# Feed-forward block: the turned gate biases and one of four integer conversions on GpSimd

## The chip, the cores and the metric

The program runs on one core of one Trainium2 chip. The metric is the device time of one execution in microseconds; the time before is the median of three runs. Engines are named as the profile names them: PE (TensorE) with its weight loads PEld, DVE (VectorE), ACT (ScalarE), POOL (GpSimd), and SP (SyncE), which here only issues DMAs.

## What is computed

Two decoder layers on `x` (16 batches, 128 rows, 128 columns): cross-attention with a geometric bias, a feed-forward block in 8-bit integers, an mLSTM-like attention whose gates have biases, and a mixture of 16 experts. The change touches the second, and the place where the gates' biases of the third are prepared:

```python
def quant_act_uint8(x):
    s = jnp.maximum(jnp.max(x), EPS) / 255.0
    q = jnp.clip(jnp.round(x / s), 0.0, 255.0) * s
    ...
def quant_linear(x, w, b):
    xq, s_in = quant_act_uint8(x)
    wq, s_w = quant_weight_int8_perchannel(w)
    bq = quant_bias_int32(b, s_in, s_w)
    return jnp.einsum('btd,fd->btf', xq, wq) + bq
...
x = x + _L0_ffn_ref(_layernorm(x))     # relu(quant_linear(x, w1, b1)), then quant_linear(h, w2, b2)
...
ig = x @ igate_kernel + igate_bias     # the gates of the block behind it
fg = x @ fgate_kernel + fgate_bias
```

The scale of an activation is the maximum over the whole tensor, so nothing of the second product can begin before every inner value is there.

## The kernel before

The kernel is written by hand, engine by engine. Each stage is a block; its engines run their own instruction lists and meet at a barrier at its end. Within a block, order comes from semaphores alone: `wait_ge` blocks an engine at that place of its list, and everything behind it.

The feed-forward block (`ffn_phase`) treats the 16 batches as four groups of four (`t` = 0 to 3, 512 columns each). After the layer norm, PE turns the groups, ACT and DVE make 8-bit integers of them (`xf`, `xq`), and PE multiplies with the first weights (L1970). ACT writes the 512 inner values per column as four chunks (`hid`, 128x512 each), and DVE takes each chunk's maximum (L1885). From the total maximum PE and DVE make the second scale (`scales(1)`: PE L1944, DVE L1849 to L1852).

Then the stretch of this change. For each group, the four chunks of `hid` are scaled and rounded by adding a large constant, 2 chunks by ACT (L1827) and 2 by DVE (`rounded(t)`, L1900) for groups 0 to 2, all four by ACT for group 3. DVE's `whole(t)` (L1906) takes the constant off, cuts at 255 and writes the group's 128x2048 values as bf16 integers (`hq`). PE multiplies them with the second weights (`second(t)`, L1980, into `psFY`), ACT scales and adds the bias (L1835), PE turns the result back (`turn_back(t)`, L1988, into `psFT`), DVE adds it to `x_sb` (`residual(t)`, L1912) and takes the layer norm's statistics (L1918). PE's order is second 0, second 1, back 0, second 2, back 1, second 3, back 2, back 3. DVE's order is rounded 0, whole 0, a chain of small operations on the output's scale (L1922 to L1872), rounded 1, whole 1, rounded 2, whole 2, whole 3, then residuals and statistics in turn.

POOL has a side task in this block: it sets `rowW` and `rowX`, and the tables `spread`, `coefT` and `desc` for later blocks, in L1784 to L1793, from the moment when the last `xq` is there. SP loads the gates' weights and biases at the block's head (L1774, L1775, semaphore `gate_in`) and then 16 transfers into `kS`. DVE splits the gates' weights in two parts (L1890, L1891) and turns the biases `gb` into `gb_turned` (L1893) while it waits for PE's product with the maxima.

Of the kernel before, what the change touches and what calls it, by code (L numbers as in the profile page):

```python
# [12 lines left out]
ALU = mybir.AluOpType  # L13
# [31 lines left out]
ROUND = 1.5 * 2.0 ** 23  # L45
# [1657 lines left out]
def wait_normalised(pe, steps, phase, t):  # L1703

    groups = B // 4 * (phase - 1) + t + 1
    pe.wait_ge(steps["dve_xn"], (4 - ACT_XN) * groups)
    pe.wait_ge(steps["act_xn"], ACT_XN * groups)
# [15 lines left out]
def ffn_phase(nc, T, sb, scope, x_sb, ctx_sb, ctxT2, ident, identb, bnst, mv, rstd, steps, later, ahead):  # L1723
# [3 lines left out]
    TG = 4  # L1727
    NT = B // TG
    BY_ACT = (2, 2, 2, FC)

    def sem(name):
        return scope.enter_context(nc.semaphore(name))
# [10 lines left out]
    hid = sb("hid", [P, NT, FC, TG * P], F32, scope)  # L1743
    hq = sb("hq", [P, NT, FC, TG * P], BF16, scope)
# [11 lines left out]
    psR = scope.enter_context(nc.psum_tensor("psFR", [P, P], F32))  # L1756

    y_ready = sem("ffn_y_ready")
    top_ready, top_psum, inv_ready, qT_psum, qT_ready, back_psum = (
        sem(n) for n in ("ffn_top_ready", "ffn_top_psum", "ffn_inv_ready", "ffn_qT_psum", "ffn_qT_ready",  # L1760
                         "ffn_back_psum"))
# [3 lines left out]
    hr_ready, hq_ready, y_psum, sc2_ready, y_done = (  # L1765
        sem(n) for n in ("ffn_hr_ready", "ffn_hq_ready", "ffn_y_psum", "ffn_sc2_ready", "ffn_y_done"))

    with nc.Block() as block:
        @block.sync
        def _(sp):  # L1770
            gk, gb, w_in = later["gk"], later["gb"], later["gate_in"]
            for k, name in enumerate(("L1_xattn_igate", "L1_xattn_fgate")):
                with nc.allow_non_contiguous_dma(reason="small gate weights, once"):
                    sp.dma_start(gk[:, :, k], T[name + "_kernel"].rearrange("(s p) h -> p s h", p=P)).then_inc(w_in, 16)  # L1774
                sp.dma_start(gb[:, k], T[name + "_bias"].rearrange("(o h) -> o h", o=1)  # L1775
                             .to_broadcast([P, H1])).then_inc(w_in, 16)
            for place, part in enumerate((0, 0, 1, 1)):
                stack_part(sp, ahead["kS"], ctxT2, place, part, ahead["kS_in"])

        @block.gpsimd  # L1780
        def _(pool):
            order = steps["pool"].on(pool)
            pool.wait_ge(xq_ready, NT)
            nc.gpsimd.memset(ahead["rowW"][:], -1.0).then_inc(ahead["rows_set"], 1)  # L1784
            nc.gpsimd.memset(ahead["rowX"][:], 1.0).then_inc(ahead["rows_set"], 1)
            spread, order_i = later["spread"], later["order_i"]
            order.add(nc.gpsimd.iota(order_i[:], pattern=[[-1, E1]], base=E1, channel_multiplier=0))
            order.add(nc.gpsimd.memset(spread[:], 0.0))
            order.add(nc.gpsimd.memset(later["coefT"][:], 0.0))
            order.sync()  # L1790
            nc.gpsimd.tensor_copy(later["desc"][:], order_i[:]).then_inc(later["moe_const"], 1)
            for part in range(NSPLIT):
                order.then(nc.gpsimd.affine_select(out=spread[:], in_=spread[:], compare_op=ALU.not_equal,  # L1793
                                                   fill=1.0, base=-E1 * part,
                                                   pattern=[[-2, EC], [-1, 2], [0, FX]], channel_multiplier=1))
            pool.sem_inc(later["moe_const"], 1)

        @block.scalar
        def _(act):
# [25 lines left out]
            for t in range(NT):  # L1825
                for c in range(BY_ACT[t]):
                    nc.scalar.activation(hid[:, t, c], hid[:, t, c], ACT.Identity, bias=round_[:, 0:1],  # L1827
# [15 lines left out]
        def _(dve):  # L1843
            v = nc.vector
            order = steps["dve"].on(dve)
            def scales(k):

                dve.wait_ge(top_psum, k + 1)
                order.then(v.tensor_reduce(topall[:, k:k + 1], psR[:], AX.X, ALU.max))  # L1849
                order.then(v.tensor_scalar(step[:, k:k + 1], topall[:, k:k + 1], Q_EPS, 1.0 / 255.0,  # L1850
                                           ALU.max, ALU.mult))
                order.then(v.reciprocal(inv[:, k:k + 1], step[:, k:k + 1]))  # L1852
                v.engine_nop().then_inc(inv_ready, 1)
# [29 lines left out]
            for n in range(NT * FC):  # L1883
# [6 lines left out]
            order.then(v.tensor_scalar(gk2[:, 0], flat_gk, W_UP, None, ALU.mult))  # L1890
            order.add(v.scalar_tensor_tensor(out=gk2[:, 1], in0=flat_gk, scalar=W_UP, in1=gk2[:, 0], op0=ALU.mult,  # L1891
                                             op1=ALU.subtract))
            order.add(v.tensor_copy(later["gb_turned"][:].rearrange("p k (r j) -> p k r j", r=2),  # L1893
                                    later["gb"][:].rearrange("p k (j r) -> p k r j", r=2)))
            scales(1)

            def rounded(t):

                for c in range(BY_ACT[t], FC):
                    order.add(v.tensor_scalar(hid[:, t, c], hid[:, t, c], inv[:, 1:2], ROUND, ALU.mult, ALU.add))  # L1900

            def whole(t):

                order.sync()
                dve.wait_ge(hr_ready, sum(BY_ACT[:t + 1]))
                v.tensor_scalar(hq[:, t], hid[:, t], ROUND, 255.0, ALU.subtract, ALU.min).then_inc(hq_ready, 1)  # L1906

            def residual(t):

# [9 lines left out]

            rounded(0)  # L1920
            whole(0)
            order.then(v.tensor_scalar(sc2[:, 0:1], ws[:, FC:], step[:, 1:2], None, ALU.mult))  # L1922
            order.then(v.tensor_copy(sc2[:, 1:2], b2[:]))
            quant_bias(sc2[:, 1:2], sc2[:, 0:1], rc1[:, 0:1])
            v.engine_nop().then_inc(sc2_ready, 1)
            for t in range(1, NT):
                rounded(t)
                whole(t)
# [8 lines left out]
        @block.tensor  # L1937
        def _(pe):
            mm_ = nc.tensor.matmul

            def widest(k):

                pe.wait_ge(top_ready, k + 1)
                mm_(psR[:], top[:, k:k + 1].to_broadcast([P, P]), ident[:], start=True,  # L1944
                    stop=True).then_inc(top_psum, 1)

            for k, q in enumerate((q1, q2)):
                pe.wait_ge(q_ready, k + 1)
                if k:
                    pe.wait_ge(qT_ready, k)  # L1950
                for c in range(FC):
                    mm = nc.tensor.transpose(psW[:, c, 0:P], q[:, c], identb[:])
                mm.then_inc(qT_psum, 1)
                if k == 0:
                    widest(0)
            for t in range(NT):
                wait_normalised(pe, steps, 1, t)
                if t >= 2:
                    pe.wait_ge(xf_ready, t - 1)
                for j in range(TG):  # L1960
                    mm = nc.tensor.transpose(psT[t % 2][:, j], xn[:, TG * t + j], ident[:])
                mm.then_inc(xT_psum, 1)
            pe.wait_ge(qT_ready, 2)
            for t in range(NT):
                pe.wait_ge(xq_ready, t + 1)
                for c in range(FC):
                    n = FC * t + c
                    if n >= 2:
                        pe.wait_ge(hid_ready, n - 1)
                    mm_(psH[n % 2][:], q1T[:, c], xq[:, TG * t:TG * t + TG], start=True,  # L1970
                        stop=True).then_inc(h_psum, 1)

            widest(1)

            def second(t):
                pe.wait_ge(hq_ready, t + 1)
                if t >= 2:
                    pe.wait_ge(y_ready, t - 1)
                for c in range(FC):
                    mm = mm_(psY[t % 2][:], q2T[:, c], hq[:, t, c], start=(c == 0), stop=(c == FC - 1))  # L1980
                mm.then_inc(y_psum, 1)

            def turn_back(t):
                pe.wait_ge(y_ready, t + 1)
                if t >= 2:
                    pe.wait_ge(y_done, t - 1)
                for j in range(TG):
                    mm = nc.tensor.transpose(psT[t % 2][:, j], xf[:, t % 2, j * P:(j + 1) * P], ident[:])  # L1988
                mm.then_inc(back_psum, 1)

            second(0)
            for t in range(1, NT):
                second(t)
                turn_back(t - 1)
            turn_back(NT - 1)
# [778 lines left out]
```

## Time and profile before

| | |
|---|---|
| median of three runs | 501.37 us (499.88 to 504.27) |
| profiled execution, its own time | 501.86 us |
| span of its trace | 500.0 us |
| busy: PE / DVE / ACT / POOL | 81% / 77% / 71% / 58% |
| mean granted TensorE clock | 0.853 of full |
| the feed-forward block | about 285 us to 325.6 us of the span |
| the four conversions L1906 | 4.8 us busy, between 310.95 us and 318.8 us |

The profile page gives each engine's busy time over the whole span, and that is an average over stages with different limits. A row of the timeline gives start, duration, engine, line, what is written from what, how many were merged, and in brackets how long the engine had been idle and who released it. Where several instructions are merged (x2, x4), the duration is from the start of the first to the end of the last.

### The profile page before, as it was taken

How to read it: one execution, taken by the hardware profiler on the slowest of the kernel's cores; microseconds unless marked ns; L12 is line 12 of the kernel's file. 1: busy time of each engine (PE TensorE's matmuls, PEld its weight loads, DVE VectorE, ACT ScalarE, POOL GpSimd, SP SyncE). 2: the span in 40 equal slices, each digit the busy share in tenths (PEclk: the TensorE clock that was granted, in tenths of full speed). 3: DMA queues.
4: the chain of work that ended last, by engine and by line, in shares of the span. 5: the costliest groups of instructions: out<-in, count | busy, mean ns of one | idle time of the engine just before them, and what ended most of it. 6: DMA issues, size and time to landing. Idle time of an engine off the chain costs nothing. (4 is left out here: it accounts for less than half of the span.)

```text
span 500.0 us, 14898 instructions
## 1 busy us (share of the span) xinstructions
PE 407.3 (81%) x5687; PEld 315.1 (63%) x5687; DVE 387.2 (77%) x931; ACT 353.8 (71%) x674; POOL 290.1 (58%) x337
## 2 busy tenths in 40 slices
PE   6677879999999999999998574670787139999996
PEld 5456758888888888888886431360565124666664
DVE  7896876888889888898888599965677677666665
ACT  3985867999898998999884477840999146645553
POOL 3656687577675877667442737033799411666652
PEclk9759999999999999999999955755555557999999
DMA  8402500000000000000000060022300000000000
GB/s 211 134 1 67 121 3 2 3 3 3 3 0 0 3 2 1 0 1 1 5 3 1 4 169 0 0 85 33 87 3 1 1 1 1 1 2 23 22 22 22
DMA packets 20463, 13.08 MB, mean 26 GB/s; under 512 B 10580, under 2 KB 17644, under 8 KB 20404
## 3 DMA queue, kind: packets, MB, share of 16 engines
q1 hardware_dynamic: 19384, 11.48, 9.0%
q0 software_dynamic: 464, 0.57, 0.6%
q8 instruction: 38, 0.62, 0.5%
q10 hardware_dynamic: 556, 0.23, 0.2%
q14 instruction: 21, 0.17, 0.1%
HBM read 6.64 MB, written 1.05 MB: 15 GB/s over the span
## 5 line engine op out<-in xcount | busy, mean ns | idle before, releaser
L1133 POOL TENSOR_TENSOR gprob<-gprob 128x512 f16<-128x512 f32 x64 | 76.3, 1208 | 54.8 <-ACT gprob L1436 54.5
L2501 POOL TENSOR_TENSOR inter<-inter 128x512 f16<-128x512 f32 x30 | 34.7, 1157 | 23.7 <-ACT inter L2553 23.7
L1436 ACT CAST gprob<-gprob 128x512 f16<-128x512 f32 x64 | 38.0, 617 | 14.0 <-DVE gprob L1523 14.0
L1523 DVE SCALAR_TENSOR_TENSOR gprob<-psG,prob 128x512 f32<-128x512 f32 x64 | 41.0, 683 | 6.2 <-issue 3.7
L1515 DVE TENSOR_REDUCE negmax<-aux 128x4 bf16<-128x512 f32 x64 | 41.6, 682 | 2.2 <-PE aux L1248 1.5
L2236 POOL TENSOR_TENSOR cmat<-cmat 128x512 f16<-128x512 f32 x32 | 35.8, 1157 | 9.7 <-ACT cmat L2320 9.7
L2546 ACT ACTIVATE act_g<-psEG 128x512 f32<-128x512 f32 x32 | 19.1, 597 | 30.7 <-PE psEU L2668 30.2
L2631 DVE TENSOR_TENSOR prod<-act_g,psEU 128x512 f32<-128x512 f32 x32 | 22.0, 687 | 23.4 <-ACT act_g L2546 23.3
L1417 ACT ACTIVATE qT<-aux,biasT 128x128 f32<-128x128 f32 x124 | 35.4, 373 | 5.0 <-PE aux L1225 5.0
L1460 ACT ACTIVATE prob<-psS 128x512 f32<-128x512 f32 x64 | 34.9, 602 | 4.6 <-PE psS L1266 4.5
L1293 PE MATMUL psV<-vx,gprob 128*128 128x65 f16 x768 | 34.1, 194 | 4.5 <-issue 2.0
L1258 PE MATMUL psS<-qT,kT 64*128 64x128 f32 x512 | 36.3, 281 | 0.0
L1293 PEld LDWEIGHTS psV<-vx,gprob 128*128 128x128 f16 x768 | 29.4, 98 | 10.3 <-issue 5.5
L1306 PE MATMUL aux<-woT,attT 128*128 128x128 f32 x256 | 32.7, 280 | 1.0 <-ACT attT L1430 1.0
L2349 DVE SCALAR_TENSOR_TENSOR cmat<-psMS,decay 128x512 f32<-128x512 f32 x32 | 20.6, 686 | 15.5 <-ACT decay L2315 15.5
L1258 PEld LDWEIGHTS psS<-qT,kT 64*128 64x128 f32 x512 | 31.1, 187 | 1.7
L1306 PEld LDWEIGHTS aux<-woT,attT 128*128 128x128 f32 x256 | 30.0, 192 | 1.3 <-ACT attT L1430 1.3
L2668 PE MATMUL psEG<-xTe,moe_w 128*128 128x512 f16 x108 | 30.5, 393 | 0.0
L2668 PE MATMUL psEU<-xTe,moe_w 128*128 128x512 f16 x108 | 30.5, 393 | 0.0
L1430 ACT COPY attT<-aux 128x512 f32<-128x512 f32 x32 | 18.7, 586 | 15.8 <-PE aux L1301 15.8
L1532 DVE TENSOR_TENSOR att<-psV,rsum 128x256 f32<-128x256 f32 x64 | 27.1, 424 | 3.3
L2675 PEld LDWEIGHTS psEY<-moe_w,inter 128*128 128x128 f16 x384 | 23.8, 98 | 6.9 <-DVE inter L2643 0.7
(368 smaller groups left out, 1181.3 us busy)
## 6 DMA issues: line engine op xcount, KB each, us to landing
kS<-ctxT SPq DMA_DIRECT2D x16, 128.0 KB, 2.6
qS<-qT SPq DMA_DIRECT2D x24, 64.0 KB, 2.2
out_dram<-x_sb SPq DMA_DIRECT2D x4, 256.0 KB, 2.3
raw<-in_L_xattn_Wq_dram SPq DMA_DIRECT2D x1, 512.0 KB, 10.6
raw<-in_L_xattn_Wk_dram SPq DMA_DIRECT2D x1, 512.0 KB, 8.7
raw<-in_L_xattn_Wv_dram SPq DMA_DIRECT2D x1, 512.0 KB, 6.8
raw<-in_L_xattn_Wo_dram SPq DMA_DIRECT2D x1, 512.0 KB, 6.2
w<-in_L_ffn_w_dram SPq DMA_DIRECT2D x2, 256.0 KB, 3.0
```

What stands on the lines that cost most here:

```text
L1133: nc.gpsimd.tensor_tensor(side(gprob2[:, pair, 1], z), side(gprob[:, pair], z), side(gprob2[:, pair, 0], z), ALU.subtract).then_inc(gplo_r ...
L1258: mm_(psS[odd][:, j], kT[rows_of(h), par, h // 2], qT[rows_of(h), par, h // 2], start=(j == 0), stop=False, skip_group_check=True)
L1293: mm = mm_(v[:, j * (DK + 1):(j + 1) * (DK + 1)], gprob2[:, u // 2, p_part, HG * (u % 2) + j], vx2[:, par, v_part, h], start=(j == 0 and p ...
L1306: mm = mm_(into, attT[:, c], woT[:, c], start=(c == 0), stop=(c == CH - 1))
L1417: ins = nc.scalar.activation(qT[:, par, c], frm[:, j], ACT.Identity, bias=biasT[:, c:c + 1])
L1436: nc.scalar.copy(side(gprob2[:, pair, 0], z), side(gprob[:, pair], z)).then_inc(gphi_ready, 1)
L1460: nc.scalar.activation(prob[:, u // 2, HG * (u % 2):HG * (u % 2) + HG], psS[u % 2][:], ACT.Exp, scale=DK ** -0.5 / W_UP ** 2).then_inc(pro ...
L1515: v.tensor_reduce(negmax[:, u], psM[u // 2][u % 2][:], AX.X, ALU.max, negate=True).then_inc(negmax_ready, 1)
L1523: v.scalar_tensor_tensor(out=side(gprob[:, pair], z), in0=psG[z][:], scalar=1e-6 * G_UP, in1=side(prob[:, pair], z), op0=ALU.max, op1=ALU. ...
L2236: nc.gpsimd.tensor_tensor(cmat2[:, b % 3, 1, g], cmat[:, b % 2, g], cmat2[:, b % 3, 0, g], ALU.subtract).then_inc(clo_ready, 1)
L2501: nc.gpsimd.tensor_tensor(inter2[:, ring, 1], inter[:, ring], inter2[:, ring, 0], ALU.subtract).then_inc(lo_ready, 1)
L2668: mm = mm_(banks[bank][:], w2[:, kind, w_part, e], xT2[:, x_part, TG * t:TG * t + TG], start=(w_part + x_part == 0), stop=(w_part == 1))
```

## The change

POOL gets a copy at the head of its list in the block, behind a wait for the four small loads: the turn of `gb` into `gb_turned`, which DVE no longer does. POOL gets, at the end of its list, the conversion of group 1 (`BY_POOL = 1`): it waits for a new semaphore that DVE raises with an empty instruction in the place of its own `whole(1)`, and raises another for which PE's `second(1)` waits. The counts of the other waits are adapted. All sizes and all other work are the same.

```diff
@@ pool
             order = steps["pool"].on(pool)
+            pool.wait_ge(later["gate_in"], 16 * 4)
+            order.add(nc.gpsimd.tensor_copy(later["gb_turned"][:].rearrange("p k (r j) -> p k r j", r=2),
+                                            later["gb"][:].rearrange("p k (j r) -> p k r j", r=2)))
             pool.wait_ge(xq_ready, NT)
...
             pool.sem_inc(later["moe_const"], 1)
+            pool.wait_ge(rounded_ready, 1)
+            nc.gpsimd.tensor_scalar(hq[:, BY_POOL], hid[:, BY_POOL], ROUND, 255.0, ALU.subtract,
+                                    ALU.min).then_inc(pool_hq_ready, 1)
@@ vector
-            order.add(v.tensor_copy(later["gb_turned"][:].rearrange("p k (r j) -> p k r j", r=2),
-                                    later["gb"][:].rearrange("p k (j r) -> p k r j", r=2)))
             scales(1)
...
                 order.sync()
                 dve.wait_ge(hr_ready, sum(BY_ACT[:t + 1]))
-                v.tensor_scalar(hq[:, t], hid[:, t], ROUND, 255.0, ALU.subtract, ALU.min).then_inc(hq_ready, 1)
+                if t == BY_POOL:
+                    v.engine_nop().then_inc(rounded_ready, 1)
+                else:
+                    v.tensor_scalar(hq[:, t], hid[:, t], ROUND, 255.0, ALU.subtract, ALU.min).then_inc(hq_ready, 1)
@@ tensor
-                pe.wait_ge(hq_ready, t + 1)
+                if t == BY_POOL:
+                    pe.wait_ge(pool_hq_ready, 1)
+                else:
+                    pe.wait_ge(hq_ready, t + 1 if t < BY_POOL else t)
```

DVE's list from the last maximum to the second scale and the first conversion, before (`topall`, `step` and `inv` are the scale):

```order
L1887 TENSOR_REDUCE top<-hmax 128x1
L1890 TENSOR_SCALAR gk<-gk 128x48
L1891 SCALAR_TENSOR_TENSOR gk<-gk 128x48
L1893 COPY gb_turned<-gb 128x16
L1849 TENSOR_REDUCE topall<-psFR 128x1
```

From the end of the scale's chain to the first residual, before:

```order
L1925 ISA
L1900 TENSOR_SCALAR hid<-hid,inv 128x512 x2
L1906 TENSOR_SCALAR hq<-hid 128x2048
L1900 TENSOR_SCALAR hid<-hid,inv 128x512 x2
L1906 TENSOR_SCALAR hq<-hid 128x2048 x2
L1912 TENSOR_TENSOR x_sb<-x_sb,psFT 128x512
```

And the same piece of the change, with its own line numbers (L1913 is the empty instruction):

```order
L1934 ISA
L1906 TENSOR_SCALAR hid<-hid,inv 128x512 x2
L1913 ISA
L1906 TENSOR_SCALAR hid<-hid,inv 128x512 x2
L1915 TENSOR_SCALAR hq<-hid 128x2048 x2
L1921 TENSOR_TENSOR x_sb<-x_sb,psFT 128x512
```

The conversion of group 1 is gone from DVE's list, and the copy L1893 as well; the rounding of group 2 now stands right behind that of group 1. On POOL the whole list of the block is now the following, with the change's line numbers:

```order
L1786 COPY gb_turned<-gb 128x16
L1789 MEMSET rowW 128x4608
L1790 MEMSET rowX 128x4608
L1792 IOTA order_i 128x16
L1793 MEMSET spread 128x1024
L1794 MEMSET coefT 128x2048
L1796 CAST desc<-order_i 128x16
L1798 AFFINE_SELECT spread<-spread 128x1024 x3
L1803 TENSOR_SCALAR hq<-hid 128x2048
```

Its first and its last row are new; the others kept their order.

## Rows read from the trace of the kernel before

**Rows 1.** Windows: stretch, busy us and count by engine, clock, DMA.

```profile
311.00:318.50 7.50, 4.70 (x13) 1.98 (x14) 7.18 (x15) 6.93 (x10) 0.00 (x0) 0.50 0.00 0
318.50:325.60 7.10, 3.73 (x20) 2.08 (x18) 6.96 (x33) 4.82 (x6) 0.00 (x0) 0.94 0.00 0
```

**Rows 2.** Timeline of DVE from the biases' copy to the last residual.

```profile
307.54 1.13 DVE L1893 COPY gb_turned<-gb 128x16 f32<-128x16 f32 x1
308.57 0.28 DVE L1849 TENSOR_REDUCE topall<-psFR 128x1 f32<-128x128 f32 x1
...
309.28 1.34 DVE L1900 TENSOR_SCALAR hid<-hid,inv 128x512 f32<-128x512 f32 x2
310.95 1.23 DVE L1906 TENSOR_SCALAR hq<-hid 128x2048 bf16<-128x2048 f32 x1 [0.34 <-ACT hid L1827]
...
314.40 1.23 DVE L1906 TENSOR_SCALAR hq<-hid 128x2048 bf16<-128x2048 f32 x1
315.55 0.88 DVE L1900 TENSOR_SCALAR hid<-hid,inv 128x512 f32<-128x512 f32 x2
316.46 2.36 DVE L1906 TENSOR_SCALAR hq<-hid 128x2048 bf16<-128x2048 f32 x2
318.74 0.68 DVE L1912 TENSOR_TENSOR x_sb<-x_sb,psFT 128x512 f32<-128x512 f32 x1
...
323.32 0.67 DVE L1912 TENSOR_TENSOR x_sb<-x_sb,psFT 128x512 f32<-128x512 f32 x1
```

**Rows 3.** Timeline of PE and ACT, same stretch.

```profile
307.30 0.79 PE L1944 MATMUL psFR<-ident,top 128*128 128x128 f32 x2 [1.79 <-DVE top L1887]
...
315.69 1.89 PE L1980 MATMUL psFY<-hq,q2T 128*128 128x512 bf16 x4 [1.56 <-DVE hq L1906]
317.37 1.06 PE L1988 MATMUL psFT<-ident,xf 128*128 128x128 f32 x4
318.22 1.62 PE L1980 MATMUL psFY<-hq,q2T 128*128 128x512 bf16 x4
319.68 0.60 PE L1988 MATMUL psFT<-ident,xf 128*128 128x128 f32 x4
320.11 1.03 PE L1980 MATMUL psFY<-hq,q2T 128*128 128x512 bf16 x4
...
322.01 0.66 PE L1988 MATMUL psFT<-ident,xf 128*128 128x128 f32 x4 [0.43 <-ACT xf L1835]
```

**Rows 4.** ACT's rounding of its ten chunks, timeline.

```profile
309.33 7.16 ACT L1827 ACTIVATE hid<-hid,round_,inv 128x512 f32<-128x512 f32 x10 [3.00 <-DVEq L1853]
```

**Rows 5.** POOL's last affine selects; L1900 alone: min/median/max ns, starts.

```profile
307.47 2.47 POOL L1793 TENSOR_SCALAR_AFFINE_SELECT spread<-spread 128x1024 bf16<-128x1024 bf16 x2
...
308.78 1.16 POOL L1793 TENSOR_SCALAR_AFFINE_SELECT spread<-spread 128x1024 bf16<-128x1024 bf16 x1
...
L1900 DVE TENSOR_SCALAR hid<-hid,inv x6: 469/481/947, 309.3 to 315.9; 128x512 f32<-128x512 f32 x6
```

**Rows 6.** Lines of POOL alone: min/median/max ns, first and last start.

```profile
L1207 POOL CAST v<-ctx_sb x1: 2112/2112/2112, 278.3 to 278.3; 128x2048 f16<-128x2048 f32 x1
...
L1163 POOL TENSOR_SCALAR turns<-arg x14: 617/617/618, 67.6 to 244.1; 128x512 f32<-128x512 f32 x14
...
L1150 POOL TENSOR_SCALAR arg<-place_now x56: 447/447/449, 45.2 to 224.9; 128x128 f32<-128x128 f32 x56
```

**Rows 7.** Head of the block: SP, DVE and POOL, and DMA issue to landing.

```profile
286.49 0.49 SPq L1775 DMA_DIRECT2D gb<-_L_xattn_fgate_bias_dram  x1
...
gb<-_L_xattn_fgate_bias_dram SPq DMA_DIRECT2D x1, 4.0 KB, 2.6
...
288.38 2.39 DVE L1690 TENSOR_SCALAR xn<-x_sb,mv,rstd 128x128 f32<-128x128 f32 x9
290.69 0.42 DVE L1876 TENSOR_SCALAR xf<-xf 128x512 f32<-128x512 f32 x1
...
306.02 0.20 POOL L1791 CAST desc<-order_i 128x16 f32<-128x16 int32 x1
```

More of the change, by code:

```diff
@@ L1729, in ffn_phase @@
     BY_ACT = (2, 2, 2, FC)
+    BY_POOL = 1
     def sem(name):
@@ L1758, in ffn_phase @@
     y_ready = sem("ffn_y_ready")
+    rounded_ready, pool_hq_ready = sem("ffn_rounded_ready"), sem("ffn_pool_hq_ready")
     top_ready, top_psum, inv_ready, qT_psum, qT_ready, back_psum = (
```

## The prediction

> **What bounds the kernel now.** I read the page first and then only the stretch of the change. On the page no engine is at its limit, so the question is who is late in the feed-forward block. The windows over its last part show it: from 311.0 to 318.5 us DVE is busy 7.18 of 7.50 us, from 318.5 to 325.6 us 6.96 of 7.10 us, while POOL does nothing in either [rows 1]. The timeline of DVE says the same instruction by instruction: from the first rounding at 309.28 us to the last residual at 323.32 us it has one idle time worth a name, 0.34 us [rows 2]. So DVE bounds the stretch, and moving 1.23 us off it looks like a gain. But the moved piece also stands on PE's path: PE starts the second product of group 1 at 315.69 us, when the conversion L1906 ends (314.40 + 1.23 = 315.63), after 1.56 us of idleness [rows 2, 3]. From there PE runs almost without a gap through turn back 0, second 2, back 1, second 3 and back 2 [rows 3]. So two chains lie side by side, DVE's own and PE's, and a piece that leaves the first can make the second late. Everything behind the block starts from `x_sb` and its statistics behind a barrier, so what is gained or lost at the last residual is carried to the end; I find no wait there that would swallow it.
>
> **The biases' copy, taken off DVE.** It lasts 1.13 us for 16 elements per partition [rows 2], which is not work. POOL's affine selects run beside it: the last two start at 307.47 and 308.78 and take 1.16 us each, so the first of them ends at 308.63, and the copy at 308.67 [rows 2, 5]. The first L1900 behind the scale repeats it: 947 ns against a median of 481, ending at 309.28 + 0.95 = 310.23, which is 0.29 after the last affine select ends (308.78 + 1.16 = 309.94) [rows 2, 5]. Such a DVE instruction stands while POOL has one under way. Without the copy DVE waits only for PE's product of the maxima, 307.30 + 0.79 = 308.09 [rows 3], plus some 0.06 us: `topall` starts at 308.15 instead of 308.57, 0.42 us earlier, and the first L1900 at 308.86. That is still behind 308.78, so it runs into the last affine select and ends at 310.23 as before, the second at 310.62. ACT, released 0.42 us earlier, has its two chunks at 308.91 + 2 x 0.72 = 310.35 [rows 4]. Conversion 0 then starts at about 310.67 instead of 310.95. Of 0.42 us, 0.28 us are left.
>
> **The same copy, put on POOL.** The last bias load is issued at 286.49 and lands 2.6 us later, at 289.1 us [rows 7]. The copy should cost about the 0.20 us of the cast of 16 elements. It falls among nine instructions L1690 of DVE (288.38 to 290.77), behind which DVE takes up `xf` at once [rows 7], so POOL may stop DVE for its length. Between 0 and 0.2 us, I take 0.15, on the path. POOL's next work waits for `xq` and moves with it.
>
> **The conversion, moved to POOL.** The empty instruction costs DVE next to nothing. It goes out when rounding 1 is done, where conversion 1 started: 314.40 - 0.28 = 314.12, and POOL is free. POOL's price for it isn't in the trace. Nearest is the cast of 128x2048 from f32 to a 16-bit type: 2.11 us. The tensor-scalar form at 512 columns takes 617 ns, which with the cast's slope of some 0.95 ns per element gives 617 + 1536 x 0.95 = 2.08 us. From above: L1150 takes 447 ns for 128 elements; if all but some 0.17 us of that were per element, 2.2 ns each, it would be 4.7 us [rows 6]. From below, no less than DVE's 1.23 us. I take 2.1 us, by the row with the same shape. Then the blocking: DVE's next two instructions, the rounding of group 2 (0.88 us), are already queued behind the empty one and start within some 0.03 us; POOL's start needs some 0.08 us. By what stood in the paragraph on the copy, one of the two must wait. I take it that both roundings go first: POOL works from 315.05 to 317.15 us, and PE starts second 1 at 317.2 instead of 315.69: 1.5 us later. Meanwhile DVE stands until 317.15, then does conversions 2 and 3 in 2.36 us, to 319.5.
>
> The Trainium skill, "SBUF — State Buffer", section "Who interferes with whom", says that a tensor-scalar or copy of DVE in a two-port mode and any GpSimd instruction exclude each other for their whole length, whoever starts first. The two stretched instructions of this trace agree (1132 ns for 16 elements, 947 against 481 ns). By the rule the loss is the forecast's; without it, the second rival's.
>
> **The sum.** PE: second 1 holds it 1.68 us (315.69 to 317.37), so back 0 starts at 318.9 instead of 317.37 and ends at about 319.85, since the clock rises from half to full at about 319.6: four turns take 1.06 us before and 0.60 after [rows 3]. Residual 0 starts at 319.9 instead of 318.74: 1.15 us late. DVE goes from residual 0 to residual 3 in 4.58 us [rows 2], so residual 3 would start at 324.5. PE can follow at the full clock: second 2, back 1, second 3 and back 2 end near 323.0, back 3 behind ACT near 324.1. So DVE carries its 1.15 us, and with 0.15 for the copy on POOL the block ends 1.3 us later. Against the profiled execution: span 500.0 + 1.3 = 501.3, its own time 501.86 + 1.3 = 503.2. The median of the runs is 0.49 below that execution's time, so 501.37 + 1.3 = 502.7 us.
>
> **The rivals.**
> - *No blocking at the conversion* (the empty instruction lets POOL in beside DVE): POOL from 314.2 to 316.3, second 1 at 316.38 (+0.7), back 0 from 318.07 to 319.13, residual 0 at 319.2, +0.45, with PE's later steps adding little; with 0.15 about +0.6: 502.0 us. For it: only part of DVE's instructions here has been seen stopped. Against: L1900 itself was one.
> - *The clock.* PE is idle before 317.2 instead of before 315.69. Rows show half clock to 319.6 with PE busy from 315.69, and full clock behind it (second at 1.03 us, against 1.68 to the next start). If it rises only later, two seconds cost some 0.65 more each and two turns some 0.46 each, 2.2 us; back 3 then ends at about 326.5 and residual 3 starts 3.2 us late: 501.37 + 3.25 + 0.15 = 504.8 us.
> - *POOL's arithmetic is slow*, 4.7 us, by the row from above: second 1 is 2.6 us later than in the forecast, the rest shifts: +3.9, 505.3 us.
> - *The other side, faster.* If POOL ends by 315.6, so in 1.4 us from 314.2, PE loses nothing. At DVE's own 1.23 us unblocked, second 1 starts 0.15 us earlier, back 0 at 317.2 and ends at 318.25; residual 0 at 318.3 is then held by PE, and the gain is 0.45 less 0.15: 501.1 us. DVE's whole 1.5 us can't be had, since residual 0 waits for PE. Against it: 2112 ns for the cast.
>
> **How the numbers follow.** Forecast (1.0 to 1.7 us lost) 0.45; no blocking 0.18; clock 0.14; slow POOL 0.13; faster 0.06; 0.04 for what I don't see. The likeliest gives 502.7 us. The medians scatter too: three runs of before lie 4.4 us apart, so I reach 0.9 us below the faster rival and 0.3 above the dearest: 500.2 to 505.6. One per cent, 5.0 us, is about what a measurement can tell from no change. No case alone reaches it; a late clock and a slow POOL together would (about +6), or a slow POOL with scatter: slower 0.06. For faster only scatter speaks: 0.03. Within 1%: 0.91.
>
> **What would show it.** Right: the conversion on POOL takes about 2.1 us; one of the roundings of group 2 or conversion 2 lasts longer than its 0.48 or 1.23 us by what POOL's takes; PE's second 1 starts near 317.2 and names POOL as releaser; the first L1900 behind the scale still ends near 310.2. Wrong: POOL's instruction under 1.5 us, a residual 0 before 318.7, or two roundings and conversion 2 at their old durations inside POOL's span. A shift outside 289 to 326 us would be a cause I don't have.

## Result: slower, and the profile after

The changed kernel takes 506.9 us (median of ten runs, 505.26 to 509.55) against 501.25 us before (ten runs, 499.22 to 504.27). The ratio is 1.0125, 95% interval 1.0107 to 1.0143. The forecast was 502.7 us in a range of 500.2 to 505.6, within 1% by a chance of 0.91: the time lies outside the range and the loss is over 1%.

| | before | after |
|---|---|---|
| profiled execution, its own time | 501.86 us | 507.87 us |
| span | 500.0 us | 506.1 us |
| mean granted TensorE clock | 0.853 | 0.848 |
| feed-forward block, its first DVE row to the first one behind its barrier | 40.74 us | 47.10 us |

The last line is the useful one. It is the time from DVE's first instruction of the block (the fill of `round_`) to its first one behind the barrier (`mv<-bnst`), 285.14 to 325.88 us before and 285.93 to 333.03 us after. Runs differ by a microsecond or more outside the block, so the experiments below are compared by it too. It grew by 6.4 us, against 6.1 us of the whole span and 5.65 us between the medians: the whole loss is in it. Ahead of the block the profiled run is 0.8 us later and behind it 1.1 us shorter, and neither part holds a changed instruction.

Windows of the changed kernel (stretch, busy us of PE, PEld, DVE, ACT, POOL, clock, DMA), which answer to [rows 1]:

```profile
311.00:318.50 7.50, 1.89 (x4) 0.44 (x4) 7.17 (x14) 6.52 (x10) 3.48 (x1) 0.50 0.00 0
318.50:330.00 11.50, 6.97 (x28) 3.95 (x28) 10.52 (x16) 3.23 (x4) 3.85 (x1) 0.63 0.00 0
```

DVE looks as busy as before, 7.17 of 7.50 us. PE fell from 4.70 to 1.89 us in the first stretch. Busy time of DVE is misleading here, as its timeline shows (it answers to [rows 2]; start, duration, engine, line, what is written from what):

```profile
308.93 0.29 DVE L1857 TENSOR_REDUCE topall<-psFR 128x1 f32<-128x128 f32 x1 [0.51 <-PE psFR L1953]
...
309.65 1.77 DVE L1906 TENSOR_SCALAR hid<-hid,inv 128x512 f32<-128x512 f32 x2
311.45 1.23 DVE L1915 TENSOR_SCALAR hq<-hid 128x2048 bf16<-128x2048 f32 x1
...
314.00 8.63 DVE L1906 TENSOR_SCALAR hid<-hid,inv 128x512 f32<-128x512 f32 x4
...
322.67 2.36 DVE L1915 TENSOR_SCALAR hq<-hid 128x2048 bf16<-128x2048 f32 x2
325.19 0.69 DVE L1921 TENSOR_TENSOR x_sb<-x_sb,psFT 128x512 f32<-128x512 f32 x1 [0.16 <-PE psFT L2000]
...
327.46 0.69 DVE L1921 TENSOR_TENSOR x_sb<-x_sb,psFT 128x512 f32<-128x512 f32 x1 [0.68 <-PE psFT L2000]
...
330.47 0.67 DVE L1921 TENSOR_TENSOR x_sb<-x_sb,psFT 128x512 f32<-128x512 f32 x1
```

Four roundings take 8.63 us instead of 1.76. Taken one by one, three of them are usual and the last lasts 7.31 us:

```profile
315.32 7.31 DVE L1906 TENSOR_SCALAR hid<-hid,inv 128x512 f32<-128x512 f32 x1
```

POOL and PE in the same stretch, which answer to [rows 3, 5]:

```profile
309.59 1.16 POOL L1798 TENSOR_SCALAR_AFFINE_SELECT spread<-spread 128x1024 bf16<-128x1024 bf16 x1
...
315.02 7.33 POOL L1803 TENSOR_SCALAR hq<-hid 128x2048 bf16<-128x2048 f32 x1 [4.27 <-DVEq L1913]
...
308.10 0.80 PE L1953 MATMUL psFR<-ident,top 128*128 128x128 f32 x2 [1.80 <-DVE top L1895]
...
322.40 1.89 PE L1992 MATMUL psFY<-hq,q2T 128*128 128x512 bf16 x4 [7.78 <-POOL hq L1803]
324.09 1.06 PE L2000 MATMUL psFT<-ident,xf 128*128 128x128 f32 x4
324.94 1.91 PE L1992 MATMUL psFY<-hq,q2T 128*128 128x512 bf16 x4
326.65 0.78 PE L2000 MATMUL psFT<-ident,xf 128*128 128x128 f32 x4
```

POOL's conversion takes 7.33 us, from 315.02 to 322.35. PE has waited 7.78 us for it when second 1 starts at 322.40, and DVE's last rounding ends 0.28 us behind it, at 322.63. One number was wrong by a factor of 3.5 (2.1 us forecast). The question for the experiments is why: is the operation slow by itself (theory S), or is a 2.1 us pass stretched by DVE (theory L)? And is the copy innocent?

### The profile page after: what moved, and what is told of

It reads as the page before. It is cut to its first block and busy times, and to the rows that moved or that the text cites. A ratio compares the mean times of both kernels' runs of the same rounds, so it can differ in the third digit from the quotient of the medians.

```text
span 506.1 us, 14899 instructions
## 1 busy us (share of the span) xinstructions
PE 407.5 (81%) x5687; PEld 316.0 (62%) x5687; DVE 393.4 (78%) x929; ACT 353.9 (70%) x674; POOL 298.5 (59%) x339
```

## Experiments

Each is the change or the kernel before with one edit. "Block" is the stretch defined above.

**The copy alone.** The kernel before, with the copy at POOL's head and all conversions on DVE. Theory A says that the conversion is the whole loss, theory B that the copy at POOL's head has a part in it.

```diff
             order = steps["pool"].on(pool)
+            pool.wait_ge(later["gate_in"], 16 * 4)
+            order.add(nc.gpsimd.tensor_copy(later["gb_turned"]...))
...
-            order.add(v.tensor_copy(later["gb_turned"]...))      # DVE, before scales(1)
             scales(1)
```

> Only the turn of the gates' biases moves to GpSimd's head; all four conversions stay on DVE. Theory A (the loss is the conversion): no more than 0.3 us either way against 501.25; in the trace topall starts 0.4 us earlier after the product of the maxima, the first L1900 behind the scale is still stretched by the last affine select, and the nine normalisations of DVE keep their 2.4 us beside POOL's 0.2 us copy. Theory B (the copy at POOL's head holds up DVE or what comes behind it, and that is part of the 5.6 us): over 1 us slower.

Measured: 499.97 us against 500.57, ratio 0.9985 (0.9962 to 1.0008); the block takes 40.58 us instead of 40.74. POOL's copy and DVE's normalisations in that kernel:

```profile
289.81 0.34 POOL L1784 COPY gb_turned<-gb 128x16 f32<-128x16 f32 x1 [4.78 <-DMA gb<-_L_xattn_fgate_bias_dram]
...
L1690 DVE TENSOR_SCALAR xn<-x_sb,mv,rstd x12: 337/343/348, 287.3 to 291.0; 128x128 f32<-128x128 f32 x12
...
309.47 1.75 DVE L1901 TENSOR_SCALAR hid<-hid,inv 128x512 f32<-128x512 f32 x2
311.26 1.23 DVE L1907 TENSOR_SCALAR hq<-hid 128x2048 bf16<-128x2048 f32 x1
```

The twelve normalisations last as long as before to within 2 ns (337 to 346 ns there), and the copy itself 0.34 us. The time can't be told from no change; theory B is out. The gain on DVE's side is as small as forecast: from PE's start on the product of the maxima (307.92) to conversion 0 (311.26) it is 3.34 us, against 310.95 - 307.30 = 3.65 before, so 0.31 us of the copy's 1.13 come back. The block as a whole is 0.16 us shorter.

**The conversion alone.** The change, with the copy back on DVE.

```diff
-            pool.wait_ge(later["gate_in"], 16 * 4)
-            order.add(nc.gpsimd.tensor_copy(later["gb_turned"]...))
+            order.add(v.tensor_copy(later["gb_turned"]...))      # DVE, before scales(1)
```

> Only the conversion of group 1 moves to GpSimd; DVE keeps the copy. Theory A: the whole loss, 506.5 to 507.5 us, POOL's conversion again near 7.3 us. Theory B: clearly less than the loss of both, under 505.5.

Measured: 506.6 us, ratio 1.0129 (1.0101 to 1.0157), block 47.15 us. POOL's pass again, and PE's turn back 1:

```profile
313.99 7.32 POOL L1800 TENSOR_SCALAR hq<-hid 128x2048 bf16<-128x2048 f32 x1 [4.57 <-DVEq L1912]
...
325.55 0.60 PE L1999 MATMUL psFT<-ident,xf 128*128 128x128 f32 x4
```

The conversion is the whole loss: theory A.

**DVE stands aside.** The change, but DVE waits for POOL's conversion by semaphore, before its first rounding of group 2.

```diff
             for t in range(1, NT):
+                if t == BY_POOL + 1:
+                    dve.wait_ge(pool_hq_ready, 1)
                 rounded(t)
```

> The change, but DVE waits by semaphore for POOL's conversion before it rounds group 2, so that POOL runs quite alone. Theory S: POOL's pass stays at 7.3 us, PE's second 1 starts as late after it, and the time is 0 to 0.6 us above the change's 506.9, since both roundings of group 2 now stand behind the pass. Theory L: the pass shrinks to 2 to 3 us and the time falls to 502 to 503.

Measured: 506.41 us, ratio 1.011 (1.0088 to 1.0131), block 46.93 us. DVE and POOL:

```profile
314.13 7.08 POOL L1803 TENSOR_SCALAR hq<-hid 128x2048 bf16<-128x2048 f32 x1 [4.27 <-DVEq L1913]
...
321.25 0.88 DVE L1906 TENSOR_SCALAR hid<-hid,inv 128x512 f32<-128x512 f32 x2 [7.26 <-POOL hq L1803]
```

Alone, the pass still takes 7.08 us. So the overlap with DVE adds 0.25 us to it (7.33 against 7.08) and is not the reason: theory L falls. I had expected the time to be at or above the change's; it is 0.5 us lower, within the scatter, and the block is 0.17 us shorter, which the shorter pass covers.

**Another pair of operations.** The change, with the same integers made in another way: times 1, plus minus ROUND. The cut at 255 is left out; a rounded value is at most 255 here, as the scale is the maximum over 255.

```diff
-            nc.gpsimd.tensor_scalar(hq[:, BY_POOL], hid[:, BY_POOL], ROUND, 255.0, ALU.subtract,
-                                    ALU.min).then_inc(pool_hq_ready, 1)
+            nc.gpsimd.tensor_scalar(hq[:, BY_POOL], hid[:, BY_POOL], 1.0, -ROUND, ALU.mult,
+                                    ALU.add).then_inc(pool_hq_ready, 1)
```

> The change with another pair of operations in POOL's conversion: times 1, plus minus ROUND (the cut at 255 is left out; rounded values are at most 255, so the integers are the same). Theory S (the pair subtract and min is slow on POOL, 3.6 ns per element): the pass takes about 2.4 us, as the mult-add rows (617 ns for 512) would give, one DVE instruction is stretched by it, second 1 starts 1.5 to 2 us later than before, and the time is that of the forecast, 502.3 to 503.2 us. Theory L (any pass of this size takes 7 us there, as DVE's instructions stretch it): 7.3 us and 506 to 507.5.

Measured: 501.26 us against 500.57, ratio 1.0014 (0.9998 to 1.0029), block 41.12 us. The stretch:

```profile
312.27 3.44 DVE L1906 TENSOR_SCALAR hid<-hid,inv 128x512 f32<-128x512 f32 x4
...
313.30 2.14 POOL L1803 TENSOR_SCALAR hq<-hid 128x2048 bf16<-128x2048 f32 x1 [4.27 <-DVEq L1913]
...
315.49 1.89 PE L1992 MATMUL psFY<-hq,q2T 128*128 128x512 bf16 x4 [2.58 <-POOL hq L1803]
...
318.27 0.69 DVE L1921 TENSOR_TENSOR x_sb<-x_sb,psFT 128x512 f32<-128x512 f32 x1 [0.16 <-PE psFT L2000]
```

The pass takes 2.14 us, nearly the 2.1 that I had priced, and nearly all of the loss is gone. Theory S gave 502.3 to 503.2 us here, and the time is 1.0 us below that: it put the pass at 2.4 us and the delay of second 1 at 1.5 to 2 us. This is the kernel that the forecast described, so its other steps can be read from it. Counted from the block's start (284.21 here, 285.14 before), second 1 starts at 31.28 instead of 30.55 us (+0.73), and residual 0 at 34.06 instead of 33.60 (+0.46). Those are the +0.7 and +0.45 of the rival "No blocking at the conversion", not the forecast's +1.5 and +1.15. POOL starts at 313.30 while the first rounding of group 2 is under way, 29.09 us into the block; the forecast had it start behind both roundings, 315.05 - 285.14 = 29.91 us into it. Then the second rounding stands. The two were queued back to back, and POOL came in between them.

**POOL's forms measured alone, and who stands beside whom.** The kernel before, with a block behind its end that works on scratch tiles. Its own time (568.32 us) means nothing.

```diff
+            one(g.tensor_scalar(half[:], src[:], ROUND, 255.0, ALU.subtract, ALU.min))      # L244
+            one(g.tensor_scalar(half[:], src[:], 1.0, -ROUND, ALU.mult, ALU.add))           # L245
+            one(g.tensor_copy(half[:], src[:]))                                             # L246
+            one(g.tensor_scalar(half[:], src[:], -ROUND, 255.0, ALU.add, ALU.min))          # L247
+            one(g.tensor_scalar(half[:], src[:], ROUND, None, ALU.subtract))                # L248
+            one(g.tensor_scalar(half[:], src[:], 255.0, None, ALU.min))                     # L249
+            one(g.tensor_scalar(full[:], src[:], ROUND, 255.0, ALU.subtract, ALU.min))      # L250
+            one(g.tensor_scalar(full[:, 0:512], src[:, 0:512], ROUND, 255.0, ALU.subtract, ALU.min))  # L251
...
+            one(g.tensor_scalar(full[:], src[:], -ROUND, 2.0, ALU.add, ALU.mult))           # L253
+            one(g.tensor_scalar(full[:], src[:], 1.0, ROUND, ALU.mult, ALU.subtract))       # L254
```

> The kernel before, with a block of its own behind the end that measures POOL's forms on scratch data (so its total time says nothing). First eleven passes of POOL quite alone: subtract-min, mult-add, plain cast, add-min, subtract alone, min alone, all 128x2048 f32 to bf16, then subtract-min to f32 at 2048 and 512 columns, mult-add at 512, add-mult at 2048, mult-subtract at 2048. Theory S: subtract-min takes 7.2 us for 2048 and about 1.8 us for 512 columns, mult-add and the cast 2.1 to 2.5 us. Theory L: all of them under 2.5 us. Then two subtract-min passes of POOL, beside each a max-reduction, an addition with one operand in PSUM, and a third DVE instruction on tiles that POOL doesn't touch: a tensor-scalar on f32 in SBUF, and an addition of two SBUF tiles. If it is an exclusion by what ports an instruction uses, the first two run at their usual 0.7 us inside POOL's pass and the third ends only behind it; if DVE in the change was held by something else (its own waits), all three run at their usual lengths.

Measured, timeline of POOL and DVE:

```profile
503.14 7.10 POOL L244 TENSOR_SCALAR probe_half<-probe_in 128x2048 bf16<-128x2048 f32 x1 [11.65 <-DVE probe_ps L214]
510.33 1.90 POOL L245 TENSOR_SCALAR probe_half<-probe_in 128x2048 bf16<-128x2048 f32 x1
512.29 1.89 POOL L246 CAST probe_half<-probe_in 128x2048 bf16<-128x2048 f32 x1
514.27 7.09 POOL L247 TENSOR_SCALAR probe_half<-probe_in 128x2048 bf16<-128x2048 f32 x1
521.44 5.38 POOL L248 TENSOR_SCALAR probe_half<-probe_in 128x2048 bf16<-128x2048 f32 x1
...
532.35 7.09 POOL L250 TENSOR_SCALAR probe_full<-probe_in 128x2048 f32<-128x2048 f32 x1
539.51 1.92 POOL L251 TENSOR_SCALAR probe_full<-probe_in 128x512 f32<-128x512 f32 x1
...
542.22 1.90 POOL L253 TENSOR_SCALAR probe_full<-probe_in 128x2048 f32<-128x2048 f32 x1
544.20 7.10 POOL L254 TENSOR_SCALAR probe_full<-probe_in 128x2048 f32<-128x2048 f32 x1
551.45 0.69 DVE L219 TENSOR_REDUCE probe_small<-probe_other 128x1 f32<-128x512 f32 x1 [48.41 <-POOLq L256]
551.49 7.09 POOL L257 TENSOR_SCALAR probe_half<-probe_in 128x2048 bf16<-128x2048 f32 x1 [0.19 <-POOL probe_full L254]
552.17 0.69 DVE L222 TENSOR_TENSOR probe_mine<-probe_left,probe_ps 128x512 f32<-128x512 f32 x1
552.89 5.96 DVE L226 TENSOR_SCALAR probe_mine<-probe_left 128x512 f32<-128x512 f32 x1
...
559.03 7.08 POOL L257 TENSOR_SCALAR probe_half<-probe_in 128x2048 bf16<-128x2048 f32 x1 [0.46 <-DVE probe_mine L226]
...
560.44 3.63 DVE L228 TENSOR_TENSOR probe_mine<-probe_left,probe_other 128x512 f32<-128x512 f32 x1
```

Subtract-min takes 7.10 us with POOL alone at work; mult-add and the plain cast 1.90 and 1.89. Theory S holds. It isn't the 16-bit result (subtract-min to f32 takes 7.09 us too, and mult-add to bf16 is fast), it doesn't hang on the subtraction (add-min takes 7.09 us), and it isn't only the minimum: mult-subtract takes 7.10 us too, and one subtraction alone 5.38. From 512 to 2048 columns subtract-min grows from 1.92 to about 7.09 us, 3.4 ns per element.

In the second half POOL runs subtract-min (L257) beside three DVE instructions, twice. It shows who stands. Beside POOL's pass a reduction and an addition with one operand in PSUM keep their 0.69 us. A tensor-scalar on f32 in SBUF, on tiles that POOL never touches, lasts 5.96 us and ends at 558.85, 0.27 us behind POOL's 558.58. The Trainium skill, "SBUF — State Buffer", "Who interferes with whom", has this as an exclusion between GpSimd and those DVE instructions that use the shared ports, among them tensor-scalar and copy in two-port modes, while a reduction never contends; the tensor-scalar (5.96 us) and the reductions (0.69 us) agree. An addition of two SBUF tiles stands as well, 3.63 us, but ends at 564.07, 2.0 us before POOL's pass does.

**Which operations are slow.** The same with other forms, POOL alone.

```diff
+            one(g.tensor_scalar(full[:], src[:], 2.0, None, ALU.add))                       # L244
+            one(g.tensor_scalar(full[:], src[:], 2.0, None, ALU.mult))                      # L245
+            one(g.tensor_scalar(full[:], src[:], 2.0, 3.0, ALU.add, ALU.add))               # L246
+            one(g.tensor_scalar(full[:], src[:], 2.0, 3.0, ALU.mult, ALU.mult))             # L247
...
+            one(g.tensor_scalar(full[:, 0:128], src[:, 0:128], other[:, 0:1], other[:, 1:2], ALU.add, ALU.mult))       # L250
+            one(g.tensor_scalar(full[:, 0:128], src[:, 0:128], other[:, 0:1], other[:, 1:2], ALU.subtract, ALU.mult))  # L251
```

> The kernel before with another block of measurements behind the end (its total time says nothing). POOL alone, in this order, 128x2048 f32 to f32 unless said: add, mult, add-add, mult-mult, mult-min, subtract-mult; then 128x128: add-mult with scalars read from SBUF, subtract-mult with scalars from SBUF, add-mult and subtract-min with constants; then subtract-mult with scalars from SBUF at 2048. If the speed hangs on which operations stand in the form, those of add and mult alone take near 1.9 us and all that hold a min or a subtract 5.4 us with one operation and 7.1 with two; at 128 columns the two forms with scalars from SBUF give 447 and about 790 ns, as L1150 and L546 do. If it hangs on having two equal or two different operations, add-add and mult-mult are slow too. Then two memsets of POOL (1.8 us each) with the same three DVE instructions beside each: a tensor-scalar on f32 in SBUF ends behind the memset, an addition of two SBUF tiles does not wait for it, as a memset reads nothing.

Measured:

```profile
504.00 5.39 POOL L244 TENSOR_SCALAR probe_full<-probe_in 128x2048 f32<-128x2048 f32 x1 [11.65 <-DVE probe_ps L214]
509.47 5.37 POOL L245 TENSOR_SCALAR probe_full<-probe_in 128x2048 f32<-128x2048 f32 x1
514.93 7.10 POOL L246 TENSOR_SCALAR probe_full<-probe_in 128x2048 f32<-128x2048 f32 x1
522.11 1.90 POOL L247 TENSOR_SCALAR probe_full<-probe_in 128x2048 f32<-128x2048 f32 x1
...
538.47 0.45 POOL L250 TENSOR_SCALAR probe_full<-probe_in,probe_other 128x128 f32<-128x128 f32 x1
539.03 0.80 POOL L251 TENSOR_SCALAR probe_full<-probe_in,probe_other 128x128 f32<-128x128 f32 x1
...
548.44 1.80 POOL L257 MEMSET probe_half<- 128x2048 bf16 x1 [0.15 <-POOL probe_full L254]
...
549.88 0.65 DVE L226 TENSOR_SCALAR probe_mine<-probe_left 128x512 f32<-128x512 f32 x1
```

I had expected all forms made of add and mult only to be fast, and that is wrong: one addition or one multiplication alone takes 5.4 us, add-add 7.1, mult-mult 1.9. Measured fast are mult-add, add-mult, mult-mult and the cast; every other pair that I ran with constants at this size took 7.1 us, and a single operation 5.4. I have no rule behind that list, only the list. Why they differ stays open. At 128 columns with scalars from SBUF, add-mult takes 0.45 us and subtract-mult 0.80. A memset of POOL also stops DVE's tensor-scalar (0.65 instead of 0.48 us, ending 0.29 behind it), while the addition of two SBUF tiles beside the other memset kept 0.69 us.

**Tables late.** The copy-only kernel, with POOL's iota, a memset and the affine selects held until DVE's last conversion is done, so that nothing stands beside the first rounding.

```diff
+            order.add(nc.gpsimd.memset(later["coefT"][:], 0.0))
+            pool.wait_ge(hq_ready, NT)
             order.add(nc.gpsimd.iota(order_i[:], ...))
             order.add(nc.gpsimd.memset(spread[:], 0.0))
-            order.add(nc.gpsimd.memset(later["coefT"][:], 0.0))
```

> Copy on POOL, all conversions on DVE, and POOL's iota, spread memset and affine selects held back until DVE's last conversion has gone out, so that nothing of POOL runs beside L1900 and L1906. If the affine select stretched the first L1900: it takes 0.48 us, conversion 0 starts when ACT's two chunks are there, 0.5 us earlier against the product of the maxima than before, 500.4 to 501.1 us in the middle, which may not be told from no change. If the tables now end behind DVE's last statistics, the block ends later and part is given back.

Measured: 501.15 us against 501.16, ratio 0.9992 (0.9966 to 1.0019), block 40.70 us.

```profile
309.69 0.88 DVE L1902 TENSOR_SCALAR hid<-hid,inv 128x512 f32<-128x512 f32 x2
311.36 1.23 DVE L1908 TENSOR_SCALAR hq<-hid 128x2048 bf16<-128x2048 f32 x1 [0.79 <-ACT hid L1831]
...
320.35 0.85 PE L1990 MATMUL psFT<-ident,xf 128*128 128x128 f32 x4
```

The two roundings need 0.88 us instead of 1.75: it was the affine select that stretched the first. But now conversion 0 waits 0.79 us for ACT, and comes 3.22 us behind PE's start on the maxima (308.14) instead of 3.34: 0.12 us won. In this run PE's turn back 1 was partly at half clock (0.85 us; 0.60 in the kernel before), and the block isn't shorter than the copy-only kernel's 40.58 us.

**Half the conversion, early and in the fast form.** POOL converts the two chunks of group 1 that ACT rounds, while DVE is in its small chain; DVE converts its own two, and PE waits for both.

```diff
-            pool.wait_ge(rounded_ready, 1)
-            nc.gpsimd.tensor_scalar(hq[:, BY_POOL], hid[:, BY_POOL], ROUND, 255.0, ALU.subtract, ALU.min)...
+            pool.wait_ge(hr_ready, 4)
+            nc.gpsimd.tensor_scalar(hq[:, BY_POOL, 0:2], hid[:, BY_POOL, 0:2], 1.0, -ROUND, ALU.mult, ALU.add)...
...
                 if t == BY_POOL:
-                    v.engine_nop().then_inc(rounded_ready, 1)
+                    v.tensor_scalar(hq[:, t, 2:], hid[:, t, 2:], ROUND, 255.0, ALU.subtract, ALU.min)...
```

> The change, but POOL converts only the two chunks of group 1 that ACT rounds (128x1024, times 1 plus minus ROUND), as soon as ACT has rounded them, which is while DVE works on the small chain of the output's scale; DVE converts its own two chunks, 128x1024. POOL's pass takes about 1.0 us. If DVE's operations on one element are not stopped by it: DVE's conversion 1 takes 0.7 us instead of 1.23, second 1 starts 0.5 us earlier than in the copy-only kernel against the block's start, and the block is 0.4 to 0.6 us shorter than that one's 40.58; as a time 499.8 to 500.6, at the edge of what can be told. If they are stopped, the chain stands for up to 1.0 us, and the block is 0 to 0.5 us longer than 40.58.

Measured: 500.62 us against 501.16, ratio 0.999 (0.997 to 1.0009), block 40.46 us.

```profile
312.68 1.05 POOL L1803 TENSOR_SCALAR hq<-hid 128x1024 bf16<-128x1024 f32 x1 [1.96 <-ACT hid L1835]
...
313.19 0.53 DVE L1877 TENSOR_TENSOR sc<-sc,rc 128x1 f32<-128x1 f32 x1
...
315.25 0.69 DVE L1913 TENSOR_SCALAR hq<-hid 128x1024 bf16<-128x1024 f32 x1
```

DVE's conversion shrinks from 1.23 to 0.69 us, but one operation of the small chain, on a single element per partition, takes 0.53 us instead of 0.16: a product of two SBUF tiles, which ends with POOL's pass. The copy and the reciprocal of one element just ahead of it, beside the same pass, kept their 0.15 and 0.16 us. Of the 0.54 us won, 0.37 are given back. The block is 0.12 us shorter than the copy-only kernel's: neither of my two cases (0.4 to 0.6 shorter, 0 to 0.5 longer) but between them. No version beats the kernel before by more than its interval.

## Why the prediction was wrong

- **The price of POOL's conversion: the step that failed.** It said "I take 2.1 us, by the row with the same shape", and from above 4.7 us. It is 7.33 us in the change and 7.1 alone. The rows used had the right shape (a cast) or operations of the fast kind (L1163 multiplies and adds, L1150 adds and multiplies), so they could bound nothing for subtract and min [rows 6]. A row that could was in the trace and I passed over it: the normalisation on POOL in the first stage, which subtracts and multiplies with scalars from SBUF, at L1150's shape:

```profile
L546 POOL TENSOR_SCALAR xn<-x_sb,mv,rstd x4: 788/842/1042, 18.7 to 23.6; 128x128 f32<-128x128 f32 x4
```

  Its shortest, 788 ns, is 341 above L1150's 447, and the difference of the two forms measured alone (0.80 against 0.45 us) is the same. Spread over 128 elements that is 2.7 ns each, which on top of the cast's 0.95 makes 3.6 ns, or 7.4 us for 2048.
- **The rival "POOL's arithmetic is slow"** was the right mechanism, at 0.13, and too small at 4.7 us and 505.3 us.
- **The rest of the sum ends right, but by two errors that cancel.** With 7.33 us in the forecast's own chain, second 1 starts at 315.05 + 7.33 + 0.05 = 322.43, 37.3 us into the block, 6.7 us late. It started 322.40 - 285.93 = 36.5 us into it, 5.9 us late, as POOL did not wait for both roundings. (That 322.43 and 322.40 look alike is chance: the block began 0.8 us later in that run.) From second 1 to residual 3 the forecast gained 0.35 us (residual 0 only 1.15 us late where second 1 is 1.5); in fact 0.44 us more were lost there, as the clock rose later. So residual 3 came 330.47 - 285.93 = 44.54 us into the block instead of 323.32 - 285.14 = 38.18, 6.4 us late, and the forecast's chain, without its 0.15 us for the copy, gives 6.4 as well.
- **DVE stands while POOL works:** right in kind. Which DVE instruction stands was wrong: the forecast let both roundings go first, and POOL came in after the first of them had begun. With the fast form the delays are then those of the rival "No blocking at the conversion" (the block +0.4 us), but not for its reason: it assumed that DVE would not stand at all, and the second rounding stood.
- **The copy off DVE:** right, 0.28 us forecast, 0.31 measured. **The copy on POOL:** priced at 0.15 us on the path; the nine normalisations take 2.40 instead of 2.39 us, so nothing.
- **The clock:** a part of this rival came true beside the slow pass. Second 2 took 1.91 us instead of 1.62 and back 1 0.78 instead of 0.60, as more of them ran at half clock. From the start of second 1 to the end of back 1 PE needed 5.03 us (322.40 to 327.43) instead of 4.59 (315.69 to 320.28), and DVE stood 0.68 us for it before residual 1. These 0.44 us and the 5.92 by which second 1 was late make up the block's 6.4; the rival had 2.2 us for PE. That PE's long wait is the cause isn't shown. With the tables late PE waited 1.57 us before second 1, as in the kernel before (1.56), and back 1 took 0.85 us; with the conversion alone it waited 7.77 us, and back 1 took 0.60.
- **The other side,** faster, needed a POOL pass under 1.4 us. No form measured comes below 1.89 us at this size.

## What to carry to other kernels

Price an operation moved to GpSimd by a row with the same operations, and only then by its shape: here the pair decided between 1.9 and 7.1 us, and a multiplication by 1 with an addition did the work of a subtraction and a cut at about a quarter of the price. In these traces what runs on GpSimd also stops DVE's f32 tensor-scalar instructions in SBUF, and so it seems the copy of the biases, which ended with an affine select (a copy of one element was not stopped). It held an addition of two SBUF tiles for about half of a tensor-scalar pass, and not at all beside a memset. So a move between these two engines frees DVE only where DVE would be idle, reducing, or taking one operand from PSUM. A DVE row far longer than its sisters is a sign of that, and its "busy" time is waiting.

## What the runs showed that I had not expected

- GpSimd, 128x2048 f32, alone: mult-add, add-mult, mult-mult and cast 1.9 us; subtract-min, add-min, add-add, mult-subtract 7.1 us; a single add, mult, subtract or min 5.4 us. One operation costs more than a fast pair.
- GpSimd gets in between two DVE instructions that are queued back to back (the change and the mult-add kernel alike: DVE's third rounding runs, the fourth stands).
- An addition of two SBUF tiles on DVE was held by a GpSimd pass but let go 2.0 us before that pass ended, while a tensor-scalar was let go 0.3 us after it.
